# Computing the third expert stage in 23 gathered blocks of 256 rows, with its shared expert dense

### What does this kernel compute?

```python
def _L2_ffn_ref(hidden_states, w1_shared, w2_shared, w1_routed, w2_routed, w_router):
    flat = hidden_states.reshape(-1, 128)                       # 2048 rows
    shared_out = silu(flat @ w1_shared) @ w2_shared             # 128 -> 512 -> 128
    topk_w, topk_idx = top_k(softmax(flat @ w_router), 2)
    topk_w = topk_w / sum(topk_w)
    cw = einsum('tk,tke->te', topk_w, one_hot(topk_idx, 8))
    for e in range(8):
        routed_out += cw[:, e:e+1] * (silu(flat @ w1_routed[e]) @ w2_routed[e])
    return shared_out + routed_out
...
x = x + L2_xattn(ctx, layernorm(x), ctx)
x = x + L2_ffn(layernorm(x))
x = x + L3_xattn(ctx, layernorm(x))
x = x + L3_ffn(layernorm(x))        # gated experts, top 2 of 8, no shared expert
```

### What was edited?

The third FFN becomes the shared expert alone (`F2` with one expert, still dense), followed by a sparse stage `R2` for the eight routed experts, which runs through the same `blocks` as `F3` with 23 blocks of 256 slots, but without the gate matrix. Routing of the third FFN now counts rows and scatters them from GpSimd during the attention and the shared expert. The routed weights are split and stored to DRAM during the second FFN, beside those of the fourth. In `R2`, VectorE makes the high part of the rows and picks the weights and row numbers of two blocks at a time; GpSimd only scatters results. The wide attention begins after the results are read back; its first projections stand at its head.

```diff
-        F2 = experts("f2", 5, 1, f2, NE + 1, 3, 4, False, ACT.Silu, 2)
+        F2 = experts("f2", 5, None, f2[NE:NE + 1], 1, 1, 4, False, ACT.Silu, 2)
...
+        R2, F3 = Experts(), Experts()
+        for s, f in enumerate((R2, F3)):
+            f.s, f.NK, f.end, f.first, f.b0 = s, 2 * NBLK, 2 * NBLK + LAG, s * NBLK, s * NB
+            f.gated, f.index, f.route, f.nth = s == 1, (5, 7)[s], (1, 2)[s], (2, 4)[s]
...
-        WFIRST = [("q", 0)] + [("v", t) for t in range(5)] + [("q", 1)]
+        WFIRST = [(("q", 0), 7), (("v", 0), 6), (("v", 1), 5)]
+        AHEAD = {F1.U + j: r for j, r in enumerate(([0, 1], [2, 3], [4], [5], [6], [7]))}
...  (SyncE)
             def load_raw(e):
+                sp.dma_start(w3raw, f3[e, :, :]).then_inc(w3_raw, 16)
                 if e:
-                    sp.wait_ge(w3_split, e)
-                sp.dma_start(w3raw, f3[e, :, :]).then_inc(w3_raw, 16)
+                    sp.wait_ge(w2_stored, w2_stored_before + 32 * e)
+                sp.dma_start(w2raw, f2[e, :, :]).then_inc(w2_raw, 16)
...
+            third_stage_weights()
+            blocks(R2)
             early_weights()
-            blocks()
...
+            blocks(F3)
...  (GpSimd)
+            routing_tables(R2.c)
+            for b, done in ((0, None), (1, 0), (2, 1), (3, 2)):
+                enter(5, b)
+                if done is not None:
+                    for t in range(TB):
+                        send_rows(R2, done, t)
+            for t in range(TB):
+                send_rows(R2, 3, t)
...
+            for j in range(NBLK):
+                send_results(R2, j)
+            enter(6, 0)
+            enter(6, 1)
...  (VectorE, in blocks)
+                def block_meta(j, n):
+                    for i in range(j, j + n):
+                        dve.wait_ge(row_in[i % len(row_in)], row_landed(f, i))
+                    r, w = j % RIN, j % WB
+                    both = wids[:, 2 * w:2 * (w + n), :]
+                    fields = rowins[:, 2 * r:2 * (r + n), D:RW].rearrange("p n (w e) -> p n w e", w=2)
+                    if j < NSTAT:
+                        for i in range(n):
+                            ins = v.tensor_copy(both[:, 2 * i:2 * i + 2, :], fields[:, 2 * i:2 * i + 2, :, j + i])
+                        st.link(ins)
+                    else:
+                        for i in range(n):
+                            ins = v.tensor_tensor(picked[:, 2 * i:2 * i + 2], fields[:, 2 * i:2 * i + 2],
+                                                  bcast(bcast(dyn[:, j + i - NSTAT, :], 2, 1), 2, 1), ALU.mult)
+                        st.link(ins)
+                        st.link(v.tensor_reduce(both, picked[:, 0:2 * n], AX.X, ALU.add))
...
+                    for i in range(n):
+                        v.tensor_scalar(idx[w + i], both[:, 2 * i:2 * i + 2, 1], FAR, None, ALU.add
+                                        ).then_inc(meta_ready, 1)
...  (VectorE, head of wide)
+                def results(b):
+                    st.link(add_results(R2, b))
+                    for t in range(b * TB, (b + 1) * TB):
+                        ins = v.bn_stats(stats[:, t, :], x[:, t, :])
+                    st.link(ins)
+                    batch_stats(b)
+
+                for b in range(3):
+                    results(b)
+                x_scale(0)
+                x_low(6, 0, xg[0])
+                for item, at in WFIRST:
+                    wide_low(item, bank(at))
...  (TensorE, in blocks)
+                    if not f.gated:
+                        pe.wait_ge(f.h_ready, f.before + k - 3)
...
                     for q in range(2):
                         w = slice((2 * c + q) * P, (2 * c + q + 1) * P)
-                        ins = mm3(bank(k % 2)[:, q * BK:(q + 1) * BK], hi[:, w], lo[:, w], bxh[s % 3], bxl[s % 3])
+                        ins = mm3(bank(k % (2 if f.gated else 4))[:, q * BK:(q + 1) * BK], hi[:, w], lo[:, w],
+                                  bxh[s % 3], bxl[s % 3])
                     ins.then_inc(f.g_ready, 1)
+                    if not f.gated:
+                        return
...
             for l in range(3):
                 feed(FFNS[l], attention(l))
+            for b in range(NB):
+                turn_back(F2, b)
             pe.wait_ge(med_lo, 1)
+            blocks(R2)
             wide()
```

More of the change, by code:

```diff
@@ L50 @@
 WS = 8
+WB = 8
+LW2 = 2 * 4 * P
 LW = 3 * 4 * P
@@ L289, in build @@
         ysum = [xn[:, :, :].rearrange("p t d -> p (t d)"), xh[:, 0:NT * D].bitcast(f32)]
+        ysum2 = [ysum[0], hhl[:, 0:NT * D].bitcast(f32)]
+        yshared = late[:, 0:NT * D]
+        w2_dram = nc.dram_tensor("w2_dram", [NE, P, 2 * LW2], f32, kind="Internal").ap()
+        w2raw, w2hi = shared[:, 3 * LW:3 * LW + LW2], w3late[:, 0:LW2]
+        w2lo = w2raw.bitcast(f32r)
+        w2slot = [(w3late[:, at:at + LW2], w3late[:, at + LW2:at + 2 * LW2]) for at in (K3LIVE, K3LIVE + 2 * LW2)]
+        w2slot += [(wh[:, at:at + LW2], wl[:, at:at + LW2]) for at in (LW2, 2 * LW2)]
+        w2slot += [(w3late[:, at:at + LW2], w3late[:, at + LW2:at + 2 * LW2])
+                   for at in [K3LIVE + 2 * s * LW2 for s in (3, 4, 5, 2)]]
         x_loaded, ctx_loaded, small_loaded = sem("x_loaded"), sem("ctx_loaded"), sem("small_loaded")
@@ L441, in turn_plan @@
                 place(plan, k, ("x", b))
-                if b == 0 and f is not F2:
+                if b == 0:
                     place(plan, k + (2 if f.gated else 3), ("q", 0))
@@ L534, in wide_plan @@
             plan = {}
-            for j, item in enumerate(F2.left):
-                place(plan, 1 + 3 * j, item)
+            for n, t in enumerate((2, 3, 4)):
+                place(plan, n, ("v", t))
+            place(plan, 1, ("results", 3))
+            place(plan, 3, ("q", 1))
+            for b in range(1, NB):
+                place(plan, 2 + 5 * b, ("x", b))
             for u in range(NU - 2):
@@ L688, in feed @@
                 early = 0 if f.route is None else 2
-                for e in range(f.U, 2 * f.U):
+                for e in range(f.U, min(2 * f.U, f.E)):
                     load_weights(f, e)
@@ L738, in load_block_weights, with load_block_rows @@
                     sp.dma_start(dst.bitcast(f32), src).then_inc(landed, 16)
-            def load_block_rows(j, at):
+            def load_block_rows(f, j, at):
                 if j >= RIN:
[L742 to L745, removed]
+                    sp.wait_ge(bt_ps, f.first + j - RIN + 1)
+                    sp.wait_ge(meta_ready, f.first + j - RIN + 1)
+                sp.wait_ge(row_in[j % len(row_in)], row_landed(f, j) - 16)
@@ L755, in dynamic_weights, with third_stage_weights @@
-            def dynamic_weights(j):
+                load_block_rows(f, j, bass.ds(at, BK))
+            def dynamic_weights(f, j):
                 e = sp.value_load(tab[0:1, 0, j - NSTAT:j - NSTAT + 1], min_val=0, max_val=NE - 1)
-                load_block_weights(j, bass.ds(e, 1))
+                load_block_weights(f, j, bass.ds(e, 1))
+            def third_stage_weights():
+                sp.wait_ge(F1.h_used, F1.NK)
+                sp.wait_ge(F2.split, 1)
+                for e in range(4):
+                    load_block_weights(R2, e, e)
+                sp.wait_ge(pv_done, 3 * UL)
+                sp.wait_ge(q_ps, 3 * B)
+                for e in range(4, 7):
+                    load_block_weights(R2, e, e)
+                sp.wait_ge(out_ready, 2 * B)
+                load_block_weights(R2, 7, 7)
@@ L770, in early_weights, with blocks @@
-                load_block_weights(6, 6)
+                load_block_weights(F3, 5, 5)
+                load_block_weights(F3, 6, 6)
                 sp.wait_ge(xo_ready, 5 * NU)
-                load_block_weights(7, 7)
-            def blocks():
+                load_block_weights(F3, 7, 7)
+            def blocks(f):
                 for half in range(2):
-                    sp.wait_ge(rows_sent[half], batches_sent(NB // 2))
+                    sp.wait_ge(rows_sent[half], batch_sent(f, 2 + half))
@@ L901, in enter @@
                 dst = xn[:, c, :]
+                if n in (5, 7) and b >= 2:
+                    pool.wait_ge(rows_sent[b % 2], batch_sent(R2 if n == 5 else F3, b - 2))
+                if n == 5:
+                    dst = rowbuf[b % 2][:, :, 0:D]
                 if n == 7:
-                    if b >= 2:
-                        pool.wait_ge(rows_sent[b % 2], batches_sent(b // 2))
                     pool.wait_ge(mean_off, b + 1)
@@ L983, in send_results @@
+                if j >= WB:
+                    pool.wait_ge(y_sent[(j - WB) % 3], results_sent(F3, j - WB))
+                g.tensor_scalar(idx[j % WB], w[:, :, 1], FAR, 0.0, ALU.add, ALU.add).then_inc(meta_ready, 1)
+            def send_results(f, j):
+                pool.wait_ge(meta_ready, f.first + j + 1)
+                if f is F3 and j == 0:
+                    for b in range(NB):
+                        results_in(pool, R2, b)
```

(152 more changed lines are left out.)

407 lines of the change are left out of this document (218 added, 189 removed).

### What does the profiler show before the change?

One profiled execution on the slowest core, in us unless ns is written; L12 is line 12 of the kernel. 1 busy time (PEld: TensorE's weight loads), 2 busy tenths in 40 slices (PEclk: granted clock), 3 DMA queues, 4 the chain that ended last, 5 costly groups with the idle time before them and its releaser, 6 DMA issues.

```text
span 1565.0 us, 21899 instructions
## 1 busy us (share of the span) xinstructions
PE 1385.4 (89%) x7201; PEld 1094.3 (70%) x7201; DVE 1015.1 (65%) x2067; ACT 855.8 (55%) x1607; POOL 535.6 (34%) x833
## 2 busy tenths in 40 slices
PE   4889898798999999889999997779999989885993
PEld 3655666454888888655578886568888878765993
DVE  4535688755676666845466776567777878755673
ACT  2434676355555555434577775456666656543662
POOL 7533241513053324331202103242333343332564
PEclk9789899899999999989999999889999999986997
DMA  5130241122622323311113100120000000133973
GB/s 156 32 93 2 68 135 68 41 81 82 176 100 102 106 97 121 101 41 62 42 41 122 54 1 1 58 104 1 1 5 12 1 16 1 39 139 101 381 274 88
DMA packets 67423, 123.13 MB, mean 79 GB/s; under 512 B 8297, under 2 KB 43937, under 8 KB 66032
## 3 DMA queue, kind: packets, MB, share of 16 engines
q1 hardware_dynamic: 40639, 104.83, 19.8%
q10 hardware_dynamic: 24176, 12.44, 2.9%
q0 software_dynamic: 2496, 4.47, 0.8%
HBM read 82.61 MB, written 29.16 MB: 71 GB/s over the span
## 4 chain that ended last, share of the span: by engine, by line
PE 68%; DVE 13%; POOL 7%; issue 6%; ACT 3%; DMA 2%; SPq 0%; ACTq 0%; POOLq 0%; DVEq 0%
PE psum L2008 12%; PE psum L2010 11%; PE psum L2009 11%; PE psum L2253 5%; PE psum L2393 4%; PE psum L2395 4%; PE psum L2394 4%; PE psum L2488 3%; PE psum L2206 2%; PE psum L2207 2%; POOL slots_dram L960 2%; PE psum L2033 1%; POOL rstd L879 1%; PE psum L2237 1%; DVE topneg L1685 1%
## 5 line engine op out<-in xcount | busy, mean ns | idle before, releaser
L1811 DVE TENSOR_TENSOR hhl<-psum,hhl 128x512 fp32r<-128x512 f32 x336 | 230.1, 687 | 83.5 <-ACT hhl L1275 81.4
L1275 ACT ACTIVATE hhl<-psum 128x512 fp32r<-128x512 f32 x336 | 199.3, 594 | 3.4 <-DVE psum L1807 3.2
L2008 PE MATMUL psum<-xh,wl 128*128 128x512 f32 x464 | 190.0, 409 | 3.2 <-DVE hhl L1811 2.5
L2009 PE MATMUL psum<-xl,wh 128*128 128x512 f32 x464 | 185.0, 399 | 0.0
L2010 PE MATMUL psum<-xh,wh 128*128 128x512 f32 x464 | 184.7, 398 | 0.0
L1052 POOL TENSOR_SCALAR shared<-shared,xstat 128x589 f32<-128x589 f32 x128 | 97.4, 762 | 224.4 <-DVE xstat L1903 223.6
L1265 ACT ACTIVATE psum<-psum 128x512 f32<-128x512 f32 x208 | 121.6, 585 | 67.9 <-PE psum L2010 66.7
L1347 ACT ACTIVATE hhl<-psum 128x512 fp32r<-128x512 f32 (+1 forms) x160 | 95.3, 596 | 109.0 <-PE psum L2488 106.9
L1807 DVE TENSOR_TENSOR psum<-act_out,psum 128x512 f32<-128x512 f32 x128 | 89.0, 696 | 85.5 <-PE psum L2010 78.6
L1685 DVE TENSOR_REDUCE topneg<-psum 128x8 f32<-128x616 f32 x96 | 76.1, 797 | 104.5 <-PE psum L2207 103.8
L1263 ACT ACTIVATE act_out<-psum 128x512 f32<-128x512 f32 x128 | 76.5, 599 | 122.1 <-PE psum L2010 121.6
(11 more groups left out here) (394 smaller groups left out, 3580.4 us busy)
## 6 DMA issues: line engine op xcount, KB each, us to landing
w3late<-w_dram SPq DMA_DIRECT2D x24, 768.0 KB
abkb<-w_dram SPq DMA_DIRECT2D x18, 768.0 KB
w_dram<-shared SPq DMA_DIRECT2D x16, 768.0 KB, 5.8
shared<-comb_dram SPq DMA_DIRECT2D x10, 1024.0 KB, 4.6
slots_dram<-late ACTq DMA_DIRECT2D x1, 9792.0 KB, 36.6
shared<-comb_dram SPq DMA_DIRECT2D x24, 256.0 KB
late<-in_f_dram SPq DMA_DIRECT2D x8, 768.0 KB, 5.5
shared<-in_f_dram SPq DMA_DIRECT2D x8, 768.0 KB, 7.9
```

What stands on the lines that cost most here:

```text
L1275: a.activation(hh[k % 4], h_bank(f, k), ACT.Copy).then_inc(f.hh_done, 1)
L1811: v.tensor_tensor(hl[k % 4], h_bank(f, k), hh[k % 4].bitcast(f32), ALU.subtract).then_inc(f.h_ready, 1)
L2008: mm(dst, ll, rh, start=start, stop=False)
L2009: mm(dst, lh, rl, start=False, stop=False)
```

### How long did it take before?

| | before |
|---|---|
| time, median of 3 | 1570.73 us |
| profiled execution, span | 1565.0 us |
| PE (TensorE matmul) busy | 1385.4 us, 89%, 7201 instructions |
| DVE (VectorE) busy | 1015.1 us, 65% |
| ACT (ScalarE) busy | 855.8 us, 55% |
| POOL (GpSimd) busy | 535.6 us, 34% |
| share of the chain that ended last | PE 68%, DVE 13%, POOL 7%, issue 6%, ACT 3%, DMA 2% |

### Did it help?

Run time went down by 4.4%.

The changed kernel takes 1504.26 us (median of six runs, 1497.62 to 1506.96) against 1572.76 us for the kernel before (six runs): a ratio of 0.9563, 95% interval 0.9535 to 0.959, so 68.5 us less. The profiled execution has a span of 1495.8 us against 1565.0 us.

A forecast was written before the change was run, and what follows sets the result against it. TensorE was taken to bound the third FFN's stretch; 30 + 80 + 25 + 20 + 5 = 160 us in place of 235 gains 75 us, giving 1,496 us, 8 times in 10 between 1,465 and 1,530 us.

The forecast's parts named there:

- The main cause: Third FFN: TensorE bounds it; 864 dense-expert matmuls at about 0.235 us each, 768 of them replaced by 23 blocks.
- nothing changes outside the stage: Rest of the kernel: no change counted there; the stage's fall from 235 to 160 us taken as the whole 75 us gain.
- The sum: Third attention's end to wide attention's first scores: 30 + 80 + 25 + 20 + 5 = 160 us in place of 235.
- The pace of a block: Sparse third FFN: 28 TensorE instructions at 0.117 us make 3.3 us; 3.5 us taken, 80 us for 23 blocks.
- The way to no gain: Block loop not overlapping across engines: 6.8 us a block, 156 us in all, about 1,572 us; chance within 0.5% 0.03.
- The lead-in: Ahead of the blocks: last batch normed, routed and scattered while the shared expert's 96 matmuls (23 us) run; 30 us.
- The tail: Behind the blocks: last scatter, 2.1 us to land, 7.7 us to read back, and the additions; 25 us.
- The 7.7 us of the forecast: Behind the blocks: time to read the scattered results back, within the 25 us of last scatter, read-back and additions.
- The head of the wide attention: After the additions: norm, transposes and first projections of the wide attention; 20 us.
- 5 us were forecast: Wide attention's start: projections that were inside F2 before the change now add about 5 us.
- 0.68 was expected in the tail: Last scatter, read-back and additions: the clock falls to about 0.68, as it does at the kernel's end before.
- The five terms: Lead-in 30, blocks 80, scatter, read-back and additions 25, wide attention's head 20, projections formerly inside F2 5: 160 us.

### Why was the prediction right, and which of its steps were off?

- **The outcome.** Forecast were 1,496 us and a range of 1,465 to 1,530 us; measured were 1504.26 us. The main cause was the one named: the dense matmuls of the routed experts were all on the path. With three of the nine dense experts left out of the kernel before, the stage fell by 66.3 us, 22.1 us an expert, so at that rate the eight routed ones cost about 177 us. The sparse stage that replaces them pays 79 us for its 23 blocks and 13.3 us for the last scatters and the read-back, and what is left around them takes 61.6 us in place of 58.4: 177 - 79 - 13.3 - 3.2 is the 81.5 us by which the stage fell, from 235.4 to 153.9 us.
- **The step that failed: that nothing changes outside the stage.** The sum put 160 us in place of 235 and took the whole difference as the gain. It put the work ahead of the stage at nothing. But the second FFN, which ends before this stage begins, became 10.4 us longer. The weights of the routed experts, which the dense kernel split when it used them, are split ahead there together with those of the fourth stage, and GpSimd took four such sets, each behind a load from DRAM, ahead of the split of an expert that TensorE then waited 9.2 us for. With one of the four moved behind that split, the wait was gone and the kernel took 1494.93 us, 9.3 us less than the change.
- **The pace of a block.** 3.3 us by TensorE's issue was forecast and 3.5 us taken; a steady block took 3.29 us (426 instructions in 50 us), all 23 took 79 us against 80 forecast. The way to no gain that the prediction named, engines that don't overlap at 6.8 us a block, did not come about. TensorE set that pace because GpSimd had only its two scatters. With the picking of weights and row numbers given back to GpSimd, a block took it 4.34 us and the kernel 1521.58 us, 17.3 us more. (The fourth stage can leave the picking there: with its gate matrix, first scatters of two blocks lie 4.74 us apart before the change, 1471.82 and 1476.56 us.) So the move of the picking to VectorE is worth about a quarter of the measured gain. That it is done for two blocks at a time is worth nothing that can be measured: one block at a time took 1503.55 us.
- **The lead-in was mis-sized:** 39 us, where 30 us were forecast from the 24 us of the fourth stage and the shared expert. The routing of the last batch took longer. Its first scatter starts 21.6 us after the attention's last addition ends (785.83 to 807.45 us); in the fourth stage before the change it was 11.6 us (1401.23 to 1412.84). The chain of work passes there through products of the shared expert that stand between the steps of the routing on TensorE, ScalarE and VectorE. The scatters of the batch before did not hold it up: GpSimd ends them 5.19 us earlier.

```profile
801.31 0.96 POOL L1024 DMA_INDIRECT slots_dram<-xn,shared  x1 [0.30 <-issue]
807.45 0.96 POOL L1024 DMA_INDIRECT slots_dram<-xn,shared  x1 [5.19 <-issue]
```

Behind the routing, the block tables and four additions of the shared expert on VectorE last until 825 us, as the chain shows. What each of these costs was not tried.

- **The tail was mis-sized the other way:** 13.3 us to the first addition of results, where 25 us were forecast to the last one. The last scatter starts at 911.83 us, 6.8 us after the blocks end, and takes 2.09 us to land. That a scatter lands about 2 us after its issue agrees with the fixed cost that the Trainium skill gives in "DMA: Bandwidth & Descriptors", section "Anatomy of one DMA — SWDGE (gpsimd) path" (about 2.0 us). The first addition starts 4.30 us after the read-back is issued. The 7.7 us of the forecast were a misreading: before the change the fourth stage has its first addition 4.72 us after the issue, and the 7.74 us end at the addition of its third batch, at 1559.48 us. After the change only the first batch's additions stand ahead of the norm; the others lie in the head or behind it.

```profile
914.02 2.12 ACTq L642 DMA_DIRECT2D hhl<-y_dram  x4
918.32 0.69 DVE L1571 TENSOR_TENSOR x<-x,xn 128x512 f32<-128x512 f32 x1 [12.98 <-DMA hhl<-y_dram]
...
1550.67 2.13 ACTq L598 DMA_DIRECT2D xh<-y_dram  x4
1555.39 0.69 DVE L1997 TENSOR_TENSOR x<-x,xn 128x512 f32<-128x512 f32 x1 [15.84 <-DMA xh<-y_dram]
...
1559.48 0.69 DVE L1997 TENSOR_TENSOR x<-x,xn 128x512 f32<-128x512 f32 x1 [0.87 <-DMA xh<-y_dram]
```

The first two lines are from the kernel after, the others from the kernel before.

- **The head of the wide attention:** 21.5 us against 20 forecast. Behind it the wide attention became 3.1 us longer (389.0 to 392.1 us, 2167 and 2182 TensorE instructions in the traces), which fits the four of its seven first projections (12 matmuls) that moved there; 5 us were forecast. The granted clock was 0.59 in the tail and 0.54 in the head, where TensorE was busy for 0.79 of 13.3 and 6.18 of 21.5 us; 0.68 was expected in the tail. The five terms add up to 156 us against 160, which is in part luck: the lead-in was 9 us over and the tail 11.7 us under.

### What carries over to other kernels?

Price a dense stage that is replaced by its TensorE issue rate, and a sparse one by blocks at the same rate plus the serial ends on both sides; here the ends were 74 us and the blocks 79. Then follow the work that is moved to earlier stages: on an in-order engine, preparation that waits for a load delays whatever stands behind it, and a single set of weights too many ahead of the split that was due cost 9.3 us, where the kernel without it gains 77.5 us. When an engine comes close to the pace of the loop, as GpSimd with two scatters, 2.6 us together, in a block of 3.3 us, even 1.7 us a block of small instructions must go elsewhere.

### What did the hardware show that was not expected?

The larger part of the price of a GpSimd that is too slow by 1 us a block came after the loop, not in it. With the picking on GpSimd, TensorE's blocks grew from 79 to 85 us, but the time from the last block to the first addition from 13.3 to 24.8 us. GpSimd still had eleven scatters to send after TensorE's last block, in place of six: the first seven at 4.34 us a pair, with picking between the pairs, the others one after another, 1.29 us apart.
